# A rebuilt prologue: first mixing weights on VectorE, float32 products for the first pair, and another order of the first steps

## The chip, the cores and the metric

The kernel runs on one NeuronCore of a Trainium2 chip. Its engines work from queues of their own and wait for each other by semaphores: TensorE (PE in the rows; PEld is its weight load), VectorE (DVE), ScalarE (ACT), GpSimd (POOL) and SyncE (SP), which only issues DMA transfers here. ScalarE issues transfers too. The metric is the device time of one execution in microseconds, lower being better; it is given as the median of several runs.

## What is computed

For 32 batch rows of 64 channels by 1024 positions:

```python
h = gelu(cond @ W0 + b0); h = gelu(h @ W1 + b1)
att = softmax(h @ W2 + b2)                       # (32, 8)
agg_w = einsum('bk,koi->boi', att, weight)       # a 64x64 mixing matrix per batch row
y = einsum('boi,bih->boh', agg_w, x) + (att @ bias_k)[:, :, None]
Q, K, V = y*q_bind, y*k_bind, y*v_bind           # 4 heads of 256
attn = where(causal, sigmoid(4 * Q @ K.T / 16), 0)
x = x + attn @ V
c = conv1d(x, 9 taps, 4 groups) + cond @ c_weight.T + fside
q = c @ Wq.T; scores = q @ keys.T                # 64 experts, the 16 best, softmax over them
z = (c @ A.T) * gate                             # 512 columns, 8 per expert
x = x + 2 * z @ B.T
```

## The kernel before

A pair is two batch rows, 128 partitions by 1024 columns; there are 16, named p0 to p15 here and (0, 0), (0, 1), (1, 0), ... in the code. All engines run the same `step(a, c, f)`: pair `a` is in the attention phase, `c` (the pair before it) in the convolution, `f` (two before) in the experts. The first four steps are written out, with `is_first` and `is_second` branches; a loop does the rest.

A pair's way: `y_product` on TensorE (mixing weights `wt_sb` by x), `y_out` on VectorE adds the bias (`yT`), `bind_k` on GpSimd makes `kT`, `scores` on TensorE, tanh on ScalarE (`th`), `masked` on VectorE (`attnT`), `m_product` on TensorE (weights `wn_sb`), whose result ScalarE and VectorE split in `m_hi` and `m_lo`, and `attn_x` on TensorE, 12 products of m with x (`x_hi`, `x_lo`). `attn_out` and `residual` on VectorE make `x1_sb`, SP regroups it by eight transfers into `xg`, `conv` on TensorE follows, `conv_out` gives `c_sb`, then `c_hi` (ScalarE), `c_lo` (GpSimd), `z_product`, the router chain on VectorE (a copy of the route product's result, then maxima, gate, `zg`), `turn`, `zt_hi` and `zt_lo`, `out_product`, `final` on VectorE and a store.

Products of z and out are made in three passes on rounded parts: `a_hi`, `a_lo`, `b_hi` and `b_lo` are made once, in the prologue, from `raw`, an area that a and then b are loaded into. y, scores, m and the convolution run on plain float32.

The prologue makes `att` by three small products and a softmax, then the mixing matrices of all 32 rows in both orders of axes (`wk_t`, `wk_n`) by four products of 512 columns on 32 rows of weights (L880), which are copied to `agg_sb`, sent to the diagonal blocks of `wt_sb` and `wn_sb` for the first four rows (L336), and stored to `agg_t` and `agg_n` (L344), from which later pairs load theirs (L293). `keep_busy` makes products of ones that nothing reads.

Order on each queue is that of the code. On SP, the loads of p2 (L293, L283) stand after the stores of the mixing matrices and a wait for their landing, and ahead of `regroup(p0)` (L312).

## Time and profile before

| | |
|---|---|
| median of 3 runs | 376.75 us (376.06 to 377.6) |
| the profiled execution | 377.46 us, span 375.7 us |
| TensorE | 357.7 us busy, 95% |
| VectorE, ScalarE, GpSimd | 224.3, 84.3 and 114.8 us busy |
| chain that ended last | TensorE 80% of the span |
| store of the output, 256 KB | lands 2.0 us after its issue (median) |
| regroup transfer, 64.5 KB | lands 2.6 us after its issue (median) |

Busy shares are means over the whole span. The kernel has a prologue, in which x, weights and a and b arrive and the first pairs run, and a regular part of one pair after another; a stage has to be read from its own stretch of the timeline. The speed of TensorE shows in the length of equal groups of products as well as in the granted clock.

### The profile page before, as it was taken

The numbers are of one execution on the slowest core, as the hardware profiler recorded it, in microseconds if no ns is written. First come the engines' busy times: TensorE is split into PE (matmuls) and PEld (weight loads), VectorE is DVE, ScalarE is ACT, GpSimd is POOL, SyncE is SP. The second block draws the span as 40 slices with busy tenths as digits, with TensorE's granted clock in tenths as the row PEclk, the third lists the DMA queues.
The fourth block names the chain that finished last, engine by engine and source line by source line (L and its number), as shares of the span: only waits on it lengthen the run. The fifth ranks groups of instructions, "written<-read, shape, count | busy, mean of one in ns | idle before, by whom it ended". The sixth has DMA issues, their size and how long they took to land.

```text
span 375.7 us, 7922 instructions
## 1 busy us (share of the span) xinstructions
PE 357.7 (95%) x2831; PEld 326.4 (87%) x2831; DVE 224.3 (60%) x591; ACT 84.3 (22%) x162; POOL 114.8 (31%) x89
## 2 busy tenths in 40 slices
PE   6977779999999999999999999999999999999996
PEld 5466768898999999898989999998989899998984
DVE  0486777565574947555665749475656657493642
ACT  4412422213030302222130303022121303030210
POOL 6044033242424042242424240422424242402110
PEclk9999899999999999999999999999999999999999
DMA  8556424151423325151514224241515142312302
GB/s 278 210 161 247 113 51 85 53 136 36 124 51 109 70 73 114 70 119 42 134 28 140 48 96 82 73 114 70 119 42 135 26 146 43 90 22 70 45 28 85
DMA packets 34767, 35.48 MB, mean 94 GB/s; under 512 B 8440, under 2 KB 27040, under 8 KB 34720
## 3 DMA queue, kind: packets, MB, share of 16 engines
q1 hardware_dynamic: 33408, 30.22, 30.9%
q10 hardware_dynamic: 1344, 5.06, 3.7%
q8 instruction: 9, 0.15, 0.2%
q14 instruction: 6, 0.05, 0.0%
HBM read 17.22 MB, written 9.46 MB: 71 GB/s over the span
## 4 chain that ended last, share of the span: by engine, by line
PE 80%; DVE 2%; DMA 1%; SPq 1%; POOL 1%; ACT 0%; issue 0%; DVEq 0%
PE ps_c L945 15%; PE ps_z L995 8%; PE ps_z L1000 8%; PE ps_z L996 8%; PE ps_z L963 7%; PE ps_z L976 7%; PE ps_z L964 7%; PE ps_y L898 6%; PE ps_y L931 5%; PE ps_s L912 3%; PE ps_t L984 2%; PE ps_s L920 2%; DMA xg<-x_sb 1%; PE ps_t L971 1%; POOL c_lo L451 1%; SPq L293 1%
## 5 line engine op out<-in xcount | busy, mean ns | idle before, releaser
L451 POOL TENSOR_TENSOR c_lo<-c_sb,c_hi 128x1024 fp32r<-128x1024 f32 x16 | 38.5, 2407 | 151.1 <-ACT c_hi L559 151.1
L963 PE MATMUL ps_z<-a_hi,c_hi 128*128 128x264 f32 x240 | 64.1, 300 | 2.5 <-ACT c_hi L559 2.5
L945 PE MATMUL ps_c<-toep_sb,xg 128*128 128x128 f32 x512 | 63.9, 278 | 0.6 <-DMA xg<-x_sb 0.6
L945 PEld LDWEIGHTS ps_c<-toep_sb,xg 128*128 128x128 f32 x512 | 59.7, 191 | 1.9 <-DMA xg<-x_sb 1.0
L964 PE MATMUL ps_z<-a_lo,c_hi 128*128 128x264 f32 x240 | 60.6, 283 | 0.0
L437 POOL TENSOR_TENSOR kT<-yT,qk 128x512 f32<-128x512 f32 x32 | 32.7, 1042 | 87.7 <-DVE yT L658 87.7
L792 DVE TENSOR_TENSOR o_sb<-ps_z,x_sb 128x512 f32<-128x512 f32 x32 | 22.1, 692 | 62.4 <-PE ps_z L1000 62.4
L995 PE MATMUL ps_z<-b_hi,zt_hi 128*128 128x512 f32 x128 | 51.0, 398 | 0.8 <-ACT zt_hi L552 0.8
L996 PE MATMUL ps_z<-b_lo,zt_hi 128*128 128x512 f32 x128 | 50.2, 392 | 0.0
L963 PEld LDWEIGHTS ps_z<-a_hi,c_hi 128*128 128x128 f32 x240 | 45.3, 189 | 2.7 <-issue 2.7
L964 PEld LDWEIGHTS ps_z<-a_lo,c_hi 128*128 128x128 f32 x240 | 45.3, 189 | 0.0
L445 POOL TENSOR_TENSOR x_lo<-x_sb,x_hi 128x1024 fp32r<-128x1024 f32 x16 | 38.1, 2383 | 3.4 <-ACT x_hi L514 3.4
L1000 PE MATMUL ps_z<-b_hi,zt_lo 128*128 128x512 f32 x128 | 35.1, 395 | 0.0
L976 PE MATMUL ps_z<-a_hi,c_lo 128*128 128x264 f32 x240 | 34.2, 285 | 0.2 <-POOL c_lo L451 0.2
L677 DVE COPY rs<-ps_t 128x64 f32<-128x64 f32 x16 | 3.6, 225 | 47.8 <-PE ps_t L971 47.8
L898 PEld LDWEIGHTS ps_y<-wt_sb,x_sb 128*128 128x128 f32 x240 | 30.6, 201 | 1.4
L976 PEld LDWEIGHTS ps_z<-a_hi,c_lo 128*128 128x128 f32 x240 | 31.1, 188 | 0.4 <-POOL c_lo L451 0.4
L521 ACT ACTIVATE q_sb<-ps_z 128x16 f32<-128x16 f32 x15 | 2.8, 184 | 126.6 <-PE ps_z L976 126.6
L898 PE MATMUL ps_y<-wt_sb,x_sb 128*128 128x128 f32 x240 | 31.0, 285 | 0.0
L995 PEld LDWEIGHTS ps_z<-b_hi,zt_hi 128*128 128x128 f32 x128 | 24.1, 188 | 6.3 <-DVE o_sb L792 1.0
L1000 PEld LDWEIGHTS ps_z<-b_hi,zt_lo 128*128 128x128 f32 x128 | 24.0, 188 | 5.8
L772 DVE SCALAR_TENSOR_TENSOR r_sb<-ps_y,cvec,vb 128x256 f32<-128x256 f32 x64 | 26.6, 478 | 3.4 <-DMA vb<-vb_d 1.8
(134 smaller groups left out, 536.4 us busy)
## 6 DMA issues: line engine op xcount, KB each, us to landing
xg<-x_sb SPq DMA_DIRECT2D x128, 64.5 KB, 2.6
x_sb<-in_x SPq DMA_DIRECT2D x16, 512.0 KB, 3.5
out<-o_sb SPq DMA_DIRECT2D x32, 256.0 KB, 2.0
raw<-in_a_t ACTq DMA_DIRECT2D x4, 528.0 KB, 8.9
bias_bc<-bias_d SPq DMA_DIRECT2D x16, 128.0 KB, 2.9
raw<-in_b_t ACTq DMA_DIRECT2D x4, 512.0 KB, 7.2
toep_sb<-in_toep ACTq DMA_DIRECT2D x1, 512.0 KB, 10.7
agg_t<-c_sb SPq DMA_DIRECT2D x4, 128.0 KB, 3.7
```

The lines of the kernel that those rows point to most:

```text
L437: nc.gpsimd.tensor_tensor(kT[:, tiles], yT[:, tiles], qk[:, tiles].unsqueeze(2).to_broadcast([P, 4, P]), ALU.mult).then_inc(k_rdy, 1)
L445: nc.gpsimd.tensor_tensor(x_lo[:], x_sb[par][:], x_hi[:].bitcast(F32), ALU.subtract).then_inc(xlo_rdy, 1)
L451: nc.gpsimd.tensor_tensor(c_lo[:], c_sb[:], c_hi[:].bitcast(F32), ALU.subtract).then_inc(clo_rdy, 1)
L772: nc.vector.scalar_tensor_tensor(out=r_sb[:, h, :], in0=ps_y[h // 2][:, (h % 2) * HD:(h % 2 + 1) * HD], scalar=cvec[:, h:h + 1], in1=vb[:, ...
L898: last = nc.tensor.matmul(y_banks(pair)[j][:, k * P:(k + 1) * P], x_sb[par][:, h, half * P:(half + 1) * P], wt_sb[par][:], start=True, sto ...
L945: last = nc.tensor.matmul(ps_c[j][:, g * P:(g + 1) * P], xg[:, j, g, k:k + M], toep_sb[:, g, k, :], start=(k == 0), stop=(k == 1))
L963: nc.tensor.matmul(bank, c_hi[:, q, :], a_hi[:, q, cols], start=(q == 0), stop=False)
L964: nc.tensor.matmul(bank, c_hi[:, q, :], a_lo[:, q, cols], start=False, stop=False)
L976: last = nc.tensor.matmul(bank, c_lo[:, q, :], a_hi[:, q, cols], start=False, stop=(q == Q - 1))
L995: nc.tensor.matmul(ps_z[j][:], zt_hi[:, k, :], b_hi[:, k, cols], start=(k == 0), stop=False)
L996: nc.tensor.matmul(ps_z[j][:], zt_hi[:, k, :], b_lo[:, k, cols], start=False, stop=False)
L1000: last = nc.tensor.matmul(ps_z[j][:], zt_lo[:, k, :], b_hi[:, k, cols], start=False, stop=(k == NT - 1))
```

## The change

The names p0, p1, ... are those of above. What it does:

- p0's two mixing matrices are made by VectorE (`pair_weights`): a new input `pair_w` holds, for every partition, the eight candidate weights of each entry; it is multiplied by p0's `att` and reduced over the eight. p1's and all others come from the general products, which now use all 128 rows (`CS`), two of 256 columns per `agg`, and stand behind p0's y, scores, m product and m-by-x products.
- z and out of p0 are one pass on unrounded float32 (`z_first` on `c_sb` and `a_raw`, `out_first` on `zt0` and `b_raw`); `a_raw` and `b_raw` are areas of their own. The splits of a and b move later: a_low(0), (1) to p1's step, a_low(2), (3) and b_low(0), (1) behind p2's attn_out, b_low(2), (3) one step further.
- `x_hi` and `x_lo` have two buffers, and GpSimd makes both parts for p0 and p1 at the start (`x_split`).
- p1's y product and y_out stand behind p0's residual path; p0's convolution is split around p1's m product as in the later steps; the fill products are gone, and `keep_warm` puts a few in the first chain.
- the zero areas are made by VectorE; `pack_m` goes on SP's queue and has 128 rows (332 KB instead of 273), ScalarE's loads of a come after its first table load, b's are issued after p0's m product.
- ScalarE issues the second half of p0's regroup; SP sends `wn_sb` of p1 and stores `agg_n` behind the first half and ahead of p2's loads.

TensorE, from p0's y product to the first m-by-x product, before (`agg` are the rows with `att`, of which before has none here):

```order
L898 MATMUL ps_y<-wt_sb,x_sb 128x128 x8
L912 MATMUL ps_s<-yT,kT 64x64 x16
L898 MATMUL ps_z<-wt_sb,x_sb 128x128 x8
L920 MATMUL ps_s<-attnT,wn_sb 128x256
L931 MATMUL ps_y<-x_hi,m_hi 128x256
```

and in the changed kernel:

```order
L1007 MATMUL ps_y<-wt_sb,x_sb 128x128 x8
L987 MATMUL ps_z<-pm,att 128x256 x2
L1023 MATMUL ps_s<-yT,kT 64x64 x16
L987 MATMUL ps_z<-pm,att 128x256 x2
L1034 MATMUL ps_s<-attnT,wn_sb 128x256
L987 MATMUL ps_c<-pm,att 128x256 x2
L1046 MATMUL ps_y<-x_hi,m_hi 128x256
```

The y product of p1 has left this stretch, three pairs of general products have come in. TensorE, from p1's scores to its first m-by-x product, before:

```order
L912 MATMUL ps_s<-yT,kT 64x64 x16
L850 MATMUL ps_t<-ones 128x128 x6
L920 MATMUL ps_s<-attnT,wn_sb 128x256
L850 MATMUL ps_t<-ones 128x128 x4
L931 MATMUL ps_y<-x_hi,m_hi 128x256
```

and in the changed kernel, from the last general products on:

```order
L987 MATMUL ps_c<-pm,att 128x256 x2
L1007 MATMUL ps_z<-wt_sb,x_sb 128x128 x8
L1023 MATMUL ps_s<-yT,kT 64x64 x16
L1063 MATMUL ps_c<-toep_sb,xg 128x128 x8
L1034 MATMUL ps_s<-attnT,wn_sb 128x256
L1063 MATMUL ps_c<-toep_sb,xg 128x128 x8
L1046 MATMUL ps_y<-x_hi,m_hi 128x256
```

p1's y product now stands here, and p0's convolution lies around p1's m product in the place of the fill. SP, around the loads of p2 (`wt_sb<-agg_t` to `x_sb<-in_x`), before:

```order
L344 DMA agg_t<-c_sb 32x1024 [waits cond_dve,cond_act]
L344 DMA agg_t<-c_sb 32x1024 x3
L344 DMA agg_n<-o_sb 32x1024 x4
L347 DMA vb<-vb_d 128x1024 [waits vb_out]
L293 DMA wt_sb<-agg_t 64x64 [waits m_mm,scratch_out]
L293 DMA wt_sb<-agg_t 64x64
L293 DMA wn_sb<-agg_n 64x64 x2
L283 DMA x_sb<-in_x 128x1024 [waits x1_rdy]
L312 DMA xg<-x_sb 128x1x129 [waits x1_rdy]
```

and in the changed kernel:

```order
L346 DMA agg_t<-c_sb 32x1024 x4
L329 DMA xg<-x_sb 128x1x129 [waits x1_rdy]
L329 DMA xg<-x_sb 128x1x129 x3
L342 DMA wn_sb<-o_sb 64x1x64 [waits agg_rdy1]
L342 DMA wn_sb<-o_sb 64x1x64
L346 DMA agg_n<-o_sb 32x1024 x4
L310 DMA wt_sb<-agg_t 64x64 [waits m_mm,scratch_out1,scratch_out0]
L310 DMA wt_sb<-agg_t 64x64
L310 DMA wn_sb<-agg_n 64x64 x2
L300 DMA x_sb<-in_x 128x1024 [waits x1_rdy]
```

The regroup (`xg`), p1's `wn_sb` and the stores of `agg_n` now stand ahead of p2's loads. VectorE, behind p2's last conv_out (of p1) up to p3's y_out, in the changed kernel; before, this place has attn_out, final, residual and y_out alone:

```order
L825 TENSOR_TENSOR c_sb<-ps_c,bias_bc 128x8x64
L855 SCALAR_TENSOR_TENSOR r_sb<-ps_y,cvec,vb 128x256 x4
L716 TENSOR_TENSOR a_lo<-a_raw,a_hi 128x1056 x2
L721 TENSOR_TENSOR b_lo<-b_raw,b_hi 128x1024 x2
L878 TENSOR_TENSOR o_sb<-ps_z,x_sb 128x512 x2
L867 TENSOR_TENSOR x_sb<-r_sb,x_sb 128x4x128 x2
L734 TENSOR_TENSOR yT<-ps_y,bias_bc 128x512 x2
```

and one step later, where before has zt_lo, conv_out, attn_out and final:

```order
L844 TENSOR_TENSOR zt_lo<-ps_t,zt_hi 128x512
L825 TENSOR_TENSOR c_sb<-ps_c,bias_bc 128x8x64
L721 TENSOR_TENSOR b_lo<-b_raw,b_hi 128x1024 x2
L855 SCALAR_TENSOR_TENSOR r_sb<-ps_y,cvec,vb 128x256 x4
L878 TENSOR_TENSOR o_sb<-ps_z,x_sb 128x512
```

The four low parts and then two more stand ahead of the final sums and of attn_out. The core of the diff:

```diff
+            sp.dma_start(pm[:], pack_m).then_inc(pm_in, 16)
             load_pair((0, 0))
+            sp.dma_start(wk0[:].rearrange("p f s k -> p (f s k)"), pair_w).then_inc(wk0_in, 16)
             load_pair((0, 1))
             sp.wait_ge(v_rows_rdy, 1)
             sp.dma_start(vb_d, v_rows[:]).then_inc(vb_out, 16)
             sp.wait_ge(vb_out, 16)
             sp.dma_start(vb[:].rearrange("p h d -> p (h d)"), vb_d.rearrange("(a c) p -> a (c p)", a=1).to_broadcast([P, D])
                          ).then_inc(vb_in, 16)
...
+            sp.wait_ge(bias_sb_rdy, 1)
+            sp.dma_start(bias_d, bias_sb[:].rearrange("b k s -> b (k s)")).then_inc(bias_out, 16)
+            sp.wait_ge(bias_out, 16)
+            load_bias((0, 1))
+            sp.dma_start(bias_bc[0][:, :, 1, :], bias_d[0:2, S:2 * S].rearrange("(a b) s -> a b s", a=1)
+                         .to_broadcast([P, 2, S])).then_inc(bias_in[0], 16)
+            sp.wait_ge(zeros, 1)
+            sp.wait_ge(agg_rdy[0], 2)
+            agg_pair(0, wt_sb, wt_in)
+            agg_store(0, agg_t)
...
+                if is_first(c):
+                    regroup(c)
+                    sp.wait_ge(agg_rdy[1], 2)
+                    agg_pair(1, wn_sb, wn_in)
+                    agg_store(1, agg_n)
+                    for form in range(2):
+                        sp.wait_ge(scratch_out[form], CH * 16)
                 if nxt is not None:
                     load_weights(nxt)
                     load_pair(nxt)
...
+            def x_split(par):
+                pool.wait_ge(x_in[par], 16)
+                nc.gpsimd.tensor_copy(x_hi[par][:], x_sb[par][:]).then_inc(xhi_rdy, 1)
+                pool.wait_ge(bind_dve, 8)
+                pool.wait_ge(xhi_rdy, 1 + par)
+                nc.gpsimd.tensor_tensor(x_lo[par][:], x_sb[par][:], x_hi[par][:].bitcast(F32),
+                                        ALU.subtract).then_inc(xlo_rdy, 1)
+            x_split(0)
+            x_split(1)
...
+            a_load(0)
+            a_load(1)
+            a_load(2)
...
+            def agg_out(form, j):
+                act.wait_ge(agg_mm, 2 * form + j + 1)
+                bank = (ps_z, ps_c)[form][j]
+                nc.scalar.activation(agg_sb[form][:, j * 512:(j + 1) * 512], bank[:],
+                                     ACT.Copy).then_inc(agg_rdy[form], 1)
...
-                if a is not None:
+                if a is not None and not is_first(a) and not is_second(a):
                     x_high(a)
                 if is_first(a):
-                    for i in range(PIECES):
-                        b_load(i)
+                    a_high(0)
+                    a_high(1)
+                    agg_out(0, 0)
+                if is_first(c):
+                    regroup_second(c)
                 if f is not None:
                     query_out(f)
                     router_exp(f)
                 if a is not None:
                     scores_tanh(a)
+                if is_first(a):
+                    agg_out(0, 1)
+                if a is not None:
                     m_out(a)
-                if is_second(a):
+                if is_first(a):
+                    agg_out(1, 0)
+                    for i in range(PIECES):
+                        b_load(i)
+                    agg_out(1, 1)
+                if is_first(c):
+                    a_high(2)
+                    a_high(3)
+                if f is not None:
+                    zt_high(f)
+                if c is not None and not is_first(c):
+                    conv_high(c)
+                if is_first(f):
                     for i in range(PIECES):
                         b_high(i)
-                if f is not None:
-                    zt_high(f)
-                if c is not None:
-                    conv_high(c)
...
+            def pair_weights(form, dst, done):
+                nc.vector.tensor_tensor(wk_prod[form], wk0[:, form],
+                                        ps_c[1][:, 0:NK].unsqueeze(1).to_broadcast([P, S, NK]),
+                                        ALU.mult).then_inc(wk_step, 1)
+                dve.wait_ge(wk_step, form + 1)
+                for lo in (0, S):
+                    nc.vector.reduce_sum(dst[0][lo:lo + S, lo:lo + S], wk_prod[form][lo:lo + S],
+                                         AX.X).then_inc(done, 1)
+            dve.wait_ge(wk0_in, 16)
+            dve.wait_ge(cond_mm, 4)
+            pair_weights(0, wt_sb, wt0_rdy)
...
+                if is_first(pair):
+                    dve.wait_ge(bias_in[0], 16)
+                    dve.wait_ge(wt_in[1], 32)
+                    dve.wait_ge(scratch_out[0], CH * 16)
...
-                if is_first(c):
-                    dve.wait_ge(consts, 2)
                 if c is not None:
                     residual(c)
-                if a is not None and not is_second(a):
+                if a is not None:
                     y_out(a)
+                if is_first(a):
+                    pair_weights(1, wn_sb, wn0_rdy)
+                    dve.wait_ge(const_step, 11)
                 if f is not None:
                     router(a, f)
                 elif a is not None:
                     bias_mask(a, 1)
                 if is_last(f):
                     final((f[0], 0), 1)
+                if is_second(a):
+                    a_low(0)
+                    a_low(1)
                 if a is not None:
                     masked(a)
-                if is_first(a):
-                    y_out((0, 1))
-                    dve.wait_ge(consts, 2)
-                if c is not None and not is_first(c):
+                if c is not None:
                     conv_out(c, 0)
                 if a is not None:
                     m_low(a)
-                if f is not None:
+                if f is not None and not is_first(f):
                     zt_low(f)
-                if c is not None and not is_first(c):
+                if c is not None:
                     conv_out(c, 1)
+                if is_second(f):
+                    b_low(2)
+                    b_low(3)
                 if is_first(a):
                     dve.wait_ge(vb_in, 16)
                 if a is not None:
                     attn_out(a)
-                if is_first(c):
-                    for i in range(PIECES):
-                        b_low(i)
-                    dve.wait_ge(scratch_out, 2 * CH * 16)
-                    dve.wait_ge(wt_in[1], 32)
-                    dve.wait_ge(wn_in[1], 32)
-                    conv_out(c, 0)
-                    conv_out(c, 1)
+                if is_first(f):
+                    a_low(2)
+                    a_low(3)
+                    b_low(0)
+                    b_low(1)
...
+            def agg(form, j):
+                bank = (ps_z, ps_c)[form][j]
+                pe.wait_ge(cond_dve, 6)
+                pe.wait_ge(bias0_rdy, 1)
+                if form == 1:
+                    pe.wait_ge(wn0_rdy, 2)
+                for s in range(2):
+                    last = nc.tensor.matmul(bank[:, s * SW:(s + 1) * SW],
+                                            att16[:, (2 * j + s) * CH:(2 * j + s + 1) * CH, :]
+                                            .rearrange("r c b -> r (c b)"),
+                                            pm[:, cm[("wk_t", "wk_n")[form]]], start=True, stop=True)
+                last.then_inc(agg_mm, 1)
...
+            def z_first(part):
+                pe.wait_ge(c_rdy, 2)
+                cols = slice(part * ZW, (part + 1) * ZW)
+                for q in range(Q):
+                    pe.wait_ge(a_in[q * PIECES // Q], 16)
+                    last = nc.tensor.matmul(z_banks((0, 0))[part][:, 0:ZW], c_sb[:, q, :], a_raw[:, q, cols],
+                                            start=(q == 0), stop=(q == Q - 1))
+                    if part == 0 and q == ROUTER_AT[0]:
+                        query_turn((0, 0))
+                    if part == 0 and q == ROUTER_AT[1]:
+                        route_product((0, 0))
+                last.then_inc(z_mm, 1)
+            def out_first(j):
+                pe.wait_ge(zhi_rdy, 1)
+                for k in range(NT):
+                    pe.wait_ge(b_in[k], 16)
+                    last = nc.tensor.matmul(ps_z[j][:], zt0[:, k, :], b_raw[:, k, j * 512:(j + 1) * 512],
+                                            start=(k == 0), stop=(k == NT - 1))
+                last.then_inc(o_mm, 1)
...
             def step(a, c, f):
+                if is_first(f):
+                    z_first(1)
                 if a is not None and not is_second(a):
                     y_product(a)
                 if is_first(f):
-                    pe.wait_ge(a_lo_rdy, PIECES)
-                if f is not None:
+                    z_first(0)
+                elif f is not None:
+                    if is_second(f):
+                        pe.wait_ge(a_lo_rdy, PIECES)
                     z_product(f)
...
+                if is_first(a):
+                    agg(1, 1)
+                    y_product((0, 1))
+                if is_second(f):
+                    pe.wait_ge(b_lo_rdy, PIECES)
                 if is_first(f):
-                    pe.wait_ge(b_lo_rdy, PIECES)
-                if f is not None:
+                    out_first(0)
+                    out_first(1)
+                elif f is not None:
                     out_product(f, 0)
-                if f is not None and (a is not None or is_last(f)):
-                    out_product(f, 1)
+                    if a is not None or is_last(f):
+                        out_product(f, 1)
...
+        "pair_w": np.tile(np.stack([wk.transpose(2, 1, 0), wk.transpose(1, 2, 0)], 1).reshape(S, 2 * S * NK), (2, 1)),
```

## Rows read from the trace of the kernel before

**Rows 1.** The windows view of two stretches: busy time and count by engine, granted TensorE clock, DMA share, GB/s.

```profile
core 0: us, PE busy (x) PEld busy (x) DVE busy (x) ACT busy (x) POOL busy (x), PEclk, DMA share, GB/s
41.00:42.00 1.00, 1.00 (x7) 1.00 (x6) 0.44 (x2) 0.95 (x3) 0.00 (x0) 0.50 0.94 341
73.10:94.49 21.39, 20.77 (x174) 19.30 (x173) 12.94 (x35) 4.46 (x9) 6.80 (x4) 1.00 0.31 84
```

**Rows 2.** The timeline of TensorE, 18 to 75 us: start, length, what; in brackets idle before.

```profile
18.36 3.76 PE L898 MATMUL ps_y<-wt_sb,x_sb 128*128 128x128 f32 x16
24.47 2.12 PE L912 MATMUL ps_s<-yT,kT 128*64 128x64 f32 x32 [2.35 <-POOL kT L437]
30.09 0.90 PE L920 MATMUL ps_s<-attnT,wn_sb 128*128 128x256 f32 x2
34.23 1.15 PE L912 MATMUL ps_s<-yT,kT 128*64 128x64 f32 x32
40.01 0.67 PE L920 MATMUL ps_s<-attnT,wn_sb 128*128 128x256 f32 x2 [3.09 <-DVE attnT L725]
48.16 1.95 PE L898 MATMUL ps_y<-wt_sb,x_sb 128*128 128x128 f32 x16
52.64 0.37 PE L963 MATMUL ps_z<-a_hi,c_hi 128*128 128x264 f32 x1 [2.52 <-ACT c_hi L559]
57.45 0.33 PE L971 MATMUL ps_t<-pp,qT_sb 128*128 128x64 f32 x2
63.34 0.67 PE L920 MATMUL ps_s<-attnT,wn_sb 128*128 128x256 f32 x2 [0.75 <-DVE attnT L725]
67.50 0.39 PE L995 MATMUL ps_z<-b_hi,zt_hi 128*128 128x512 f32 x1
73.10 1.95 PE L898 MATMUL ps_y<-wt_sb,x_sb 128*128 128x128 f32 x16
74.80 0.37 PE L963 MATMUL ps_z<-a_hi,c_hi 128*128 128x264 f32 x1
82.91 2.05 PE L945 MATMUL ps_c<-toep_sb,xg 128*128 128x128 f32 x16 [0.62 <-DMA xg<-x_sb]
```

**Rows 3.** The DMA issues at 1, 2, 26 and 77 us: size, us to landing.

```profile
x_sb<-in_x SPq DMA_DIRECT2D x1, 512.0 KB, 6.3
...
x_sb<-in_x SPq DMA_DIRECT2D x1, 512.0 KB, 8.4
...
agg_n<-o_sb SPq DMA_DIRECT2D x2, 128.0 KB, 6.4
...
x_sb<-in_x SPq DMA_DIRECT2D x1, 512.0 KB, 3.8
xg<-x_sb SPq DMA_DIRECT2D x1, 64.5 KB, 5.3
```

**Rows 4.** The timeline of VectorE, 28 to 69 us.

```profile
28.37 0.42 DVE L733 TENSOR_REDUCE cvec<-cprod 128x4 f32<-128x256 f32 x1
36.31 2.72 DVE L784 TENSOR_TENSOR x_sb<-r_sb,x_sb 128x512 f32<-128x512 f32 x2
45.59 4.62 DVE L637 TENSOR_TENSOR b_lo<-raw,b_hi 128x1024 fp32r<-128x1024 f32 x4
51.32 1.28 DVE L784 TENSOR_TENSOR x_sb<-r_sb,x_sb 128x512 f32<-128x512 f32 x2
67.07 1.66 DVE L772 SCALAR_TENSOR_TENSOR r_sb<-ps_y,cvec,vb 128x256 f32<-128x256 f32 x4
```

**Rows 5.** The timeline of GpSimd, 6 to 71 us.

```profile
6.11 0.61 POOL L427 CAST m_lo<-x_sb 128x512 fp32r<-128x512 f32 x1
23.37 2.04 POOL L437 TENSOR_TENSOR kT<-yT,qk 128x512 f32<-128x512 f32 x2 [16.10 <-DVE yT L658]
35.53 2.35 POOL L445 TENSOR_TENSOR x_lo<-x_sb,x_hi 128x1024 fp32r<-128x1024 f32 x1 [3.38 <-ACT x_hi L514]
68.23 2.41 POOL L451 TENSOR_TENSOR c_lo<-c_sb,c_hi 128x1024 fp32r<-128x1024 f32 x1 [8.32 <-ACT c_hi L559]
```

**Rows 6.** The timeline of SP, which issues transfers: start, time to issue, what.

```profile
39.47 5.14 SPq L312 DMA_DIRECT2D xg<-x_sb  x8
51.82 1.13 SPq L293 DMA_DIRECT2D wt_sb<-agg_t  x2
```

377 lines of the change are left out of this document (205 added, 172 removed).

## The prediction

> **What bounds the kernel now.** I read first the stages, then TensorE's timeline, then the engines it waits for. The work goes in 16 pairs of batch rows; pair n is called p0, p1, p2, ... here. From p3's y product at 73.10 us on, TensorE is busy 20.8 of 21.4 us [rows 1]: there a pair costs about 21 us and no edit of a prologue changes that. Everything before 73.10 is prologue. So the question is one date: when does TensorE start p3's y product, and when p4's (94.49)?
>
> In the timeline of TensorE [rows 2] the reader is to see the gaps and two speeds. The same 16 instructions of a y product take 3.76 us at 18.36 and 1.95 at 48.16: the first is the slow clock level (1.2 GHz), the second the fast one (2.4), though the granted clock reads 1.00 in both stretches. At 41 to 42 us the record itself shows 0.50, after an idle time of 3.09 us; after one of 2.52 us (before 52.64) the speed stays high [rows 1, 2]. The prologue's waits are: y product of p0 only at 18.36; scores of p0 at 24.47 behind GpSimd's kT; p1's m product at 40.01 behind VectorE; z product of p0 at 52.64 behind the rounding of c.
>
> **The change, part by part.** Times below are dates in the profiled execution, whose own time is 377.46 us, 0.71 above the median of 376.75.
>
> *Start.* The warm-up products no longer wait for the masks and the 8 of them start near 1.1 us; first real product at 4.6 instead of 5.2. This 0.6 us does not decide: next is data. The mixing weights of p0 are now a product and two reductions on VectorE, from the added `pair_w` (512 KB). On SP's queue ahead of it stand 225, 332 (`pack_m`, grown and moved here) and 512 KB. Before, x of p0, with 737 KB of that queue up to its end, landed at 1.3 + 6.3 = 7.6, and 512 KB more at 1.7 + 8.4 = 10.1, so 2.5 us per 512 KB while ScalarE's queue loads too [rows 3]. Hence x of p0 at 7.6 + 332 KB (1.6 us) = 9.2, `pair_w` at 11.7, less 0.7 because ScalarE's loads start 1.3 us later and take half the rate: 11.0; x of p1 at 13.5. No row shows the VectorE product and the reductions: the nearest are 0.42 us for a reduction of 256 columns and 0.64 for an operation of 512 [rows 4]; for 512 columns I take 0.7 each, 2.1 in all (bounds 1.3 and 3). **y of p0 at 13.2** (12 to 15) against 18.36.
>
> *p0's attention.* y slow, 3.8 us: 17.0. GpSimd now also rounds x and makes its low parts for both pairs ahead of kT. For p1 that starts at 13.5: cast 1.2 (twice the 0.61 of half the columns) and low part 2.4, so GpSimd is free at 17.1, kT 1.02 each: 19.2 [rows 5]. First general mixing product (two of 256 columns, 1.8 us slow) fits under it. Scores end at 20.6. Then tanh 0.4, mask 0.4, m product at 21.55 against 30.09: the y product of p1 (3.8 us) is now behind it. The second general product (0.9 fast) is hidden by the tanh and mask. ScalarE's m_hi waits for one copy of such a product (0.6): 22.2 to 23.0; VectorE's m_lo to 23.9; p0's m-by-x products end at 25.2 against 34.2. The clock: before, the 32 small score products take 2.12 us at 24.47 and 1.15 at 34.23, and the m product in between, at 30.09, 0.90 where 0.67 is usual, so the level rose some 6 to 7 us after the work resumed at 24.47; here work runs almost without a gap from 13.2, so I take the fast level from 20 on. **Gain here 9.0.**
>
> *From p0's products to x1.* attn_out 1.66 us, ending 1.1 after the products; residual 1.28 without GpSimd beside it (2.72 with it) [rows 4], and none is beside it here: x1 of p0 at 27.6 against 39.0. **Gain 11.4.** All that follows hangs on this date by two paths.
>
> *Path of TensorE.* y of p1 (waits for weights sent at 22.2, 26.0 to 27.8) is no longer early: its y_out now stands behind the residual, 27.6 to 28.9; kT to 30.35; scores to 30.95. Then the regroup: four transfers each on SP (0.64 us to issue [rows 6]) and ScalarE, landed 2.6 us after issue in the median (the table); the last of SP's is issued at 29.6 and lands at 32.5 with the loads of b beside it. The first half of p0's convolution ends at 33.2. VectorE has put two a_low ahead of the mask (1.2 us each by b_low, four in 4.62 [rows 4]): bias masks to 30.4 (held by kT), a_low to 32.9, mask to 33.35. The two weights of p1 for m are issued at 30.2 to 31.4 and land by 33.5. Three paths meet: m product at 33.5, second half of the convolution to 35.8, m-by-x to 37.3, and the new z_first(1) needs no c_hi, so no 2.5 us wait: 8 products of 264 columns. Price: y has 0.2125 us per 128 columns at the fast level (1.70 for 8, 73.10 to 74.80), so 0.44 each, 3.5 in all: **done at 40.8**.
>
> *Path of SP.* p2's y also needs x of p2. On SP behind the regroup: 2 weights (1.2), 4 stores of the general weights (2.3), their landing (6.4 when beside loads [rows 3], 2.0 for an undisturbed store of the output (the table); b is in by then, I take 2.3), 4 weight loads (two take 1.13 [rows 6], so 2.4 in all), then x (landed 3.8 after issue [rows 3]). 30.2 + 1.2 + 2.3 + 2.3 + 2.4 + 3.8 = 42.2; with 0.3 for the gaps between **42.5**. So SP ends last by 1.7 us, and y of p2 starts at 42.5 against 48.16. An idle time of 1.7 stays under the 2.52 that kept the speed.
>
> *p2 to p3.* y 1.7, five of eight products of z_first(0) 2.2, router's product at 46.6. From there to the m product it took 5.9 us (57.45 to 63.34) by the VectorE chain [rows 2]; the same now: 52.5. TensorE's own work in between is 4.2 (three z products, scores, half a convolution), so 1.7 us are idle where it was 0.75. Turn, half convolution and m-by-x: 4.2 us as from 63.34 to 67.5. out_first: 8 products of 512 columns at 0.85: 6.8 against 5.6 before; z_first as a whole 7.0 against 5.8 before. So float32 costs 2.4 us in work, and buys the removal of c_hi, c_lo and of the splits of a and b from the path. p3's y at 52.5 + 4.2 + 6.8 = 63.5 less 0.4 for a shorter wait of the bias mask on GpSimd: **63.1 against 73.10, gain 10.0**.
>
> *Given back in the next pair.* The splits are not gone. After p2's attn_out VectorE does a_low(2), a_low(3), b_low(0), b_low(1): 4.8 us, held besides by GpSimd's c_lo. The two `final` of p0 come 1.2 us later relative to p3's y than they did, and behind them SP stores, loads and regroups p2: its convolution, which waited 0.62 us with a landing of 5.3 (x beside it 3.8) [rows 3], waits 1.8 if the landing is that long again and not at all if it is 3.3: I take +0.5. Then b_low(2), b_low(3) stand between conv_out and attn_out of p2/p3: 1.15 us each after conv_out, which ends 1.0 us after the m-by-x products start; these last 1.5. out_product waits for both: 1.0 + 2.3 + 0.1 - 1.5 = 1.9 to 2.0 idle. **Sum: 10.0 - 0.5 - 2.0 = 7.5.** 377.46 - 7.5 = 369.96; on the median 369.25.
>
> A page on this: row and rule meet at b_low(3). A residual begun at 36.31 took 2.72 us, not 1.28; x_lo lay on GpSimd to 37.88, and the two halves, 1.28 us without a hold, ended 1.15 after that [rows 4, 5]. The Trainium skill, "SBUF — State Buffer", on the shared port pair, states that the one of the two engines that starts first holds the pair for the whole instruction and the other blocks; the trace agrees. Its result, where GpSimd is first, is the first rival.
>
> **The rivals.** (1) *GpSimd first.* c_lo starts at 68.23, 1.18 us after conv_out ended (67.05, where attn_out's first row stands) [rows 4, 5]; b_low(2) ends after 1.16. If c_lo (2.4 us) gets in ahead of b_low(3), out_product waits 4.4 instead of 2.0: gain 5.1, 371.7. For: a tie within 0.02 us. Against: b_low(3) is queued already.
> (2) *The clock falls.* From 27.8 to 33.5 TensorE works in pieces. If it goes slow there, 3.4 us (41.0 to 44.3 before) run at half rate: 1.7 us, and with a slow p0 part up to 3.5. Gain 4 to 6, 371.8. For: 3.09 idle did it before. Against: no single gap here is above 1.5.
> (3) *Data come earlier.* If `pair_w` and x of p1 land 1.5 to 3 us sooner, or the fast level is there before p0's y, everything up to p3 moves: gain 9.5 to 10.5, 366.7.
> (4) *Waits only move.* The three paths that meet at 33.5 and SP's chain each slip by 2 us and the second pair gives back 4.4: gain under 1.9, 376.
> (5) *Slower: SP's queue.* The general weights' store for wn is now in the middle of SP's chain, and x of p2 behind its landing. If ScalarE's b loads and regroup are still in flight, each store lands after 6.4 and the regroup after 5.3 [rows 3], and TensorE stands idle over 3 us, so the clock falls too (1.7). p2's y is then at 48 + 1.7, nothing is gained, and the 2.4 us of float32 work and 2.5 given back make it 379. It decides from x of p2 landing after about 48.3 (42.5 + 7.5 - 1.7); for slower by over 0.5% after 50. Against: b's 2 MB, issued from 23.7, are 5 to 6 us of transfer, by half of the 2.5 us per 512 KB that two queues had.
> That the change does not do what it says (p0's weights still late) is the case of y of p0 after 17; it is part of (4).
>
> **How the numbers follow.** Forecast 0.50 (gain 5.8 to 9.3); (1) 0.17; (2) 0.10; (3) 0.11; (4) 0.07; (5) 0.05. A measurement of this kernel tells about 0.5%, 1.9 us, from no change: faster 0.88, same 0.07, slower 0.05. The range leaves out (5), most of (4) and the tail of (3): 366.2 to 374.5.
>
> **What would show it.** Right: y of p0 at 12 to 15 us, x1 of p0 ready near 27.6, y of p2 behind DMA of x and not behind z_first, p3's y near 63, idle of about 2 us behind VectorE's b_lo before the out product of p1, then pairs of 21 us. Wrong: `pair_w` not the gate of y of p0; kT of p0 not behind GpSimd's x_lo of p1; a stretch with granted clock 0.50 after 20 us; p4's y later than 90.

## The result, and the profile after

The changed kernel takes 374.56 us (median of 10 runs, 373.34 to 375.72) against 376.62 for the kernel before (10 runs, 375.85 to 377.88): ratio 0.9945, interval 0.9931 to 0.9959. It is faster by 2.1 us; 7.5 were forecast. The profiled execution took 374.31 us (span 372.6), 3.15 less than that of before.

The timeline of TensorE in the changed kernel; the rows answer to [rows 2]:

```profile
14.37 3.69 PE L1007 MATMUL ps_y<-wt_sb,x_sb 128*128 128x128 f32 x16 [2.40 <-DVE wt_sb L700]
21.92 0.67 PE L1034 MATMUL ps_s<-attnT,wn_sb 128*128 128x256 f32 x2 [0.21 <-DVE attnT L801]
26.52 1.95 PE L1007 MATMUL ps_z<-wt_sb,x_sb 128*128 128x128 f32 x16
30.18 0.69 PE L1023 MATMUL ps_s<-yT,kT 128*64 128x64 f32 x16 [1.71 <-POOL kT L470]
31.08 0.78 PE L1023 MATMUL ps_s<-yT,kT 128*64 128x64 f32 x16 [0.22 <-POOL kT L470]
35.18 3.55 PE L1063 MATMUL ps_c<-toep_sb,xg 128*128 128x128 f32 x16 [3.32 <-DMA xg<-x_sb]
38.57 0.60 PE L1034 MATMUL ps_s<-attnT,wn_sb 128*128 128x256 f32 x2
42.24 3.72 PE L1090 MATMUL ps_z<-a_raw,c_sb 128*128 128x264 f32 x16
45.80 1.95 PE L1007 MATMUL ps_y<-wt_sb,x_sb 128*128 128x128 f32 x16
66.62 1.95 PE L1007 MATMUL ps_y<-wt_sb,x_sb 128*128 128x128 f32 x16
84.39 0.50 PE L1148 MATMUL ps_z<-b_hi,zt_hi 128*128 128x512 f32 x1 [1.73 <-DVE b_lo L721]
90.09 1.95 PE L1007 MATMUL ps_y<-wt_sb,x_sb 128*128 128x128 f32 x16
100.21 2.05 PE L1063 MATMUL ps_c<-toep_sb,xg 128*128 128x128 f32 x16 [0.90 <-DMA xg<-x_sb]
```

Down to p1's y (26.52) it runs nearly to plan. Then TensorE waits 3.32 us for p0's regroup, and the first half of p0's convolution takes 3.55 us where 2.0 is usual. p3's y starts at 66.62 (73.10 before, gain 6.5); at p4's y 4.4 are left, at p5's (115.19 before, 111.77 after) 3.4.

The DMA view of the changed kernel, issues of two stretches (23 to 27 us, 28 to 30.6), as in [rows 3]:

```profile
b_raw<-in_b_t ACTq DMA_DIRECT2D x4, 512.0 KB, 8.1
...
xg<-x_sb SPq DMA_DIRECT2D x4, 64.5 KB, 6.4
xg<-x_sb ACTq DMA_DIRECT2D x4, 64.5 KB, 7.2
```

The windows view of the same time, as in [rows 1]:

```profile
28.00:30.00 2.00, 0.47 (x5) 0.27 (x3) 2.00 (x4) 0.00 (x0) 1.01 (x2) 1.00 1.02 410
31.00:32.00 1.00, 0.78 (x16) 0.59 (x16) 0.97 (x2) 0.09 (x1) 0.03 (x1) 0.76 1.03 418
32.00:38.00 6.00, 2.82 (x13) 2.82 (x14) 2.65 (x5) 0.29 (x1) 0.00 (x0) 0.50 0.76 232
```

The DMA engines are full (share 1.02), with b's 2 MB and the four stores of `agg_t` (128 KB each, issued from 23.7), while the regroup's 64.5 KB pieces stand among them. The last of b's four loads, issued at 25.0, landed 10.4 us later, at 35.4. The granted clock falls within 31 to 32, while TensorE is at the second half of p1's scores (31.08 to 31.86) and before its wait for the regroup begins, and is 0.50 from 32 to 38.

VectorE and GpSimd in the changed kernel, between p2's attn_out and p1's out product ([rows 4, 5] answer to them):

```profile
60.90 4.22 DVE L716 TENSOR_TENSOR a_lo<-a_raw,a_hi 128x1056 fp32r<-128x1056 f32 x2
65.04 2.35 DVE L721 TENSOR_TENSOR b_lo<-b_raw,b_hi 128x1024 fp32r<-128x1024 f32 x2
67.31 1.27 DVE L878 TENSOR_TENSOR o_sb<-ps_z,x_sb 128x512 f32<-128x512 f32 x2
81.98 2.35 DVE L721 TENSOR_TENSOR b_lo<-b_raw,b_hi 128x1024 fp32r<-128x1024 f32 x2
```

```profile
60.46 2.37 POOL L484 TENSOR_TENSOR c_lo<-c_sb,c_hi 128x1024 fp32r<-128x1024 f32 x1 [8.29 <-ACT c_hi L608]
83.24 3.35 POOL L484 TENSOR_TENSOR c_lo<-c_sb,c_hi 128x1024 fp32r<-128x1024 f32 x1 [8.32 <-ACT c_hi L608]
```

At 60.46 GpSimd was first and a_low took 4.22 for two; at 83.24 VectorE's b_low was first and GpSimd's pass took 3.35.

### The profile page after: what moved, and what is told of

Its sections match the earlier page's. It is cut to its first block, busy times and chain, and to the rows that moved or that the text cites. A ratio compares the mean times of both kernels' runs of the same rounds, so it can differ in the third digit from the quotient of the medians.

```text
span 372.6 us, 7900 instructions
## 1 busy us (share of the span) xinstructions
PE 352.9 (95%) x2805; PEld 321.0 (86%) x2805; DVE 228.2 (61%) x601; ACT 83.5 (22%) x165; POOL 112.3 (30%) x84
## 4 chain that ended last, share of the span: by engine, by line
PE 83%; DVE 7%; DMA 6%; issue 2%; SPq 1%; ACT 0%; DVEq 0%
PE ps_c L1063 15%; PE ps_z L1148 8%; PE ps_z L1153 8%; PE ps_z L1149 7%; PE ps_y L1007 7%; PE ps_z L1120 7%; PE ps_z L1121 7%; PE ps_z L1129 6%; PE ps_y L1046 6%; PE ps_s L1023 3%; DMA xg<-x_sb 3%; DMA wk<-in_pair_w 3%; PE ps_s L1034 2%; PE ps_z L1103 2%; PE ps_t L1137 2%
## 5 line engine op out<-in xcount | busy, mean ns | idle before, releaser
L1120 PE MATMUL ps_z<-a_hi,c_hi 128*128 128x264 f32 x224 | 60.0, 300 | 0.0
L1121 PE MATMUL ps_z<-a_lo,c_hi 128*128 128x264 f32 x224 | 56.6, 284 | 0.0
L1148 PE MATMUL ps_z<-b_hi,zt_hi 128*128 128x512 f32 x120 | 47.9, 399 | 2.5 <-DVE b_lo L721 1.7
L1149 PE MATMUL ps_z<-b_lo,zt_hi 128*128 128x512 f32 x120 | 47.1, 392 | 0.0
L1121 PEld LDWEIGHTS ps_z<-a_lo,c_hi 128*128 128x128 f32 x224 | 42.3, 189 | 0.0
L1120 PEld LDWEIGHTS ps_z<-a_hi,c_hi 128*128 128x128 f32 x224 | 42.3, 189 | 0.1
L1007 PEld LDWEIGHTS ps_y<-wt_sb,x_sb 128*128 128x128 f32 x240 | 30.6, 201 | 4.8 <-issue 3.6
L478 POOL TENSOR_TENSOR x_lo<-x_sb,x_hi 128x1024 fp32r<-128x1024 f32 x14 | 33.4, 2382 | 0.0
L1153 PE MATMUL ps_z<-b_hi,zt_lo 128*128 128x512 f32 x120 | 32.9, 395 | 0.0
L1129 PE MATMUL ps_z<-a_hi,c_lo 128*128 128x264 f32 x224 | 31.8, 284 | 0.0
L1129 PEld LDWEIGHTS ps_z<-a_hi,c_lo 128*128 128x128 f32 x224 | 29.0, 188 | 0.0
## 6 DMA issues: line engine op xcount, KB each, us to landing
xg<-x_sb SPq DMA_DIRECT2D x124, 64.5 KB, 2.5
```

Of the source, the lines that this page charges most:

```text
L478: nc.gpsimd.tensor_tensor(x_lo[par][:], x_sb[par][:], x_hi[par][:].bitcast(F32), ALU.subtract).then_inc(xlo_rdy, 1)
L1007: last = nc.tensor.matmul(y_banks(pair)[j][:, k * P:(k + 1) * P], x_sb[par][:, h, half * P:(half + 1) * P], wt_sb[par][:], start=True, sto ...
L1120: nc.tensor.matmul(bank, c_hi[:, q, :], a_hi[:, q, cols], start=(q == 0), stop=False)
L1121: nc.tensor.matmul(bank, c_hi[:, q, :], a_lo[:, q, cols], start=False, stop=False)
L1129: last = nc.tensor.matmul(bank, c_lo[:, q, :], a_hi[:, q, cols], start=False, stop=(q == Q - 1))
L1148: nc.tensor.matmul(ps_z[j][:], zt_hi[:, k, :], b_hi[:, k, cols], start=(k == 0), stop=False)
```

## The experiments

Theory A: b's loads, issued at 23.5 to 26.0 us, delay the regroup, and the clock falls; together they cost the 3.5 us by which p3's y is late. Rival B: the late `pair_w` (landed 12.1, forecast 11.0). Rival C: the low parts of a and b. The kernels ran in six groups, each on one chip with the kernel before beside it: e1 to e4, e5 to e7, e8 to e10, e11 and e12, e13 and e14, and e15. The median of before lay between 376.17 and 377.02 in these groups, so a difference of a few tenths between kernels of two groups says nothing. Each median is of 5 to 10 executions. The dates are those of the profiled execution, and "conv" is the first half of p0's convolution, start and length; where a row of the timeline parts it in two, only the start stands.

| kernel | median, us | ratio to before | y p0 | y p1 | conv p0 | m p1 | y p2 | m p2 | y p3 | y p4 |
|---|---|---|---|---|---|---|---|---|---|---|
| changed kernel | 374.56 | 0.993 to 0.996 | 14.37 | 26.52 | 35.18, 3.55 | 38.57 | 45.80 | 55.60 | 66.62 | 90.09 |
| e1 | 371.70 | 0.985 to 0.989 | 14.24 | 27.30 | 32.11, 2.25 | 34.46 | 42.66 | 52.57 | 63.60 | 87.05 |
| e2 | 373.30 | 0.989 to 0.994 | 14.96 | 28.93 | 36.52, 1.95 | 38.31 | 45.55 | 55.35 | 66.38 | 90.44 |
| e3 | 379.01 | 1.004 to 1.008 | 15.00 | 27.22 | 36.57 | 41.57 | 51.72 | 61.54 | 72.56 | 96.01 |
| e4 | 375.12 | 0.992 to 0.997 | 15.13 | 27.22 | 35.49, 3.78 | 39.07 | 46.74 | 56.55 | 67.57 | 91.02 |
| e5 | 372.33 | 0.988 to 0.993 | 12.11 | 24.04 | 32.37, 3.66 | 35.86 | 43.10 | 52.91 | 63.93 | 87.38 |
| e6 | 371.99 | 0.988 to 0.994 | 14.15 | 27.33 | 32.50 | 34.92 | 44.16 | 54.06 | 65.10 | 87.50 |
| e7 | 373.78 | 0.991 to 0.994 | 11.80 | 27.10 | 34.45, 3.78 | 38.02 | 45.38 | 56.35 | 67.38 | 89.79 |
| e8 | 372.42 | 0.986 to 0.991 | 12.36 | 29.59 | 35.86, 2.05 | 38.21 | 45.51 | 55.31 | 66.34 | 89.79 |
| e9 | 372.78 | 0.988 to 0.993 | 11.79 | 26.95 | 31.75, 2.05 | 34.11 | 41.41 | 51.21 | 62.23 | 85.70 |
| e10 | 370.02 | 0.981 to 0.989 | 11.70 | 28.14 | 32.95, 2.05 | 34.84 | 42.07 | 52.00 | 63.03 | 85.30 |
| e11 | 373.45 | 0.991 to 0.995 | 12.03 | 24.11 | 29.47, 3.45 | 32.76 | 39.99 | 52.44 | 65.09 | 88.54 |
| e12 | 373.37 | 0.991 to 0.995 | 11.99 | 23.91 | 29.43, 3.27 | 32.54 | 39.77 | 52.22 | 64.90 | 87.16 |
| e13 | 371.99 | 0.986 to 0.991 | 11.67 | 26.22 | 31.41, 3.63 | 34.88 | 42.11 | 53.88 | 66.51 | 88.46 |
| e14 | 372.68 | 0.983 to 0.991 | 12.09 | 24.58 | 29.75, 2.66 | 32.25 | 39.49 | 54.02 | 66.00 | 88.91 |
| e15 | 372.14 | 0.983 to 0.990 | 11.75 | 26.49 | 31.30, 2.05 | 33.19 | 40.42 | 50.27 | 61.30 | 83.70 |

A profiled execution need not lie at the median: e9's took 369.88 and e15's 367.58, the shortest of their six each, and e8's 374.19 and e2's 374.52, the longest. Runs of e15 alone went from 367.58 to 373.04, those of e1 from 371.10 to 372.69.

### b's loads

**e1: b's loads early.**

```diff
             act.dma_start(toep_sb[:], toep).then_inc(toep_in, 16)
+            for i in range(PIECES):
+                act.dma_start(b_raw[:, i], b_t[:, i]).then_inc(b_in[i], 16)
...
-                    for i in range(PIECES):
-                        b_load(i)
```

> The changed kernel with ScalarE's four loads of b issued at 11 us, right behind the Toeplitz load, instead of at 23.5. Theory D (the regroup of p0, landed 6.0 to 7.6 us after its issue, lies behind b on the 16 DMA engines; this holds p0's convolution to 35.18 and lets the clock fall): the regroup lands 2.5 to 3.3 us after issue, the first convolution starts at 31 to 32 us, the granted clock stays 1.00 there, p2's y comes at 42 to 43 instead of 45.8, p3's y near 63.3 instead of 66.6, and the median is 3 to 3.5 us under the changed kernel's 374.56, near 371.3 (ratio to before 0.986). Rival S (what holds p2's y is SP's chain of stores and loads, x of p2 landed at 44.9): p2's y comes no earlier than 44.5, and the median gains at most 1 us. Rival V (VectorE's two a_low ahead of the mask hold p1's m product at 33.5 anyway): m product at 34, gain 2 at most against the 3.5.

371.70 us, 2.9 under the changed kernel. Its DMA issues at 28 to 31 us:

```profile
xg<-x_sb SPq DMA_DIRECT2D x4, 64.5 KB, 3.1
xg<-x_sb ACTq DMA_DIRECT2D x4, 64.5 KB, 2.9
```

With b in, the same eight transfers land in half the time, TensorE has no wait for them, and p3's y and p4's y stand at 63.60 and 87.05: the forecast's dates were 63.1 and 87.0. Theory A holds in its first part. Two other things moved with it: p1's y waited 0.68 us, and the gap ahead of p1's scores was 1.26 us in place of 1.71, with the clock at 1.00 from 20 us on.

**e3: b's loads behind ScalarE's half of the regroup.**

```diff
                     regroup_second(c)
+                    for i in range(PIECES):
+                        b_load(i)
...
-                    for i in range(PIECES):
-                        b_load(i)
```

> The changed kernel with the four loads of b issued by ScalarE right behind its half of p0's regroup (from 31 us) instead of ahead of it. Theory D: the regroup lands in 2.5 to 3.3 us and the convolution starts at 31 to 32 with the fast clock, as in the kernel with b early; but b (5 us of transfer from 32 on) now lies beside wn of p1, the stores of agg_n and x of p2, so these land up to 4 us later: p2's y at 44 to 46, median between 372 and 375. If it is as good as b early (371.3), contention with SP's later chain does not count; if the convolution still starts near 35, the loads of b were not what delayed the regroup.

379.01 us, slower than before. Most pieces of the regroup landed in 2.5 to 3.4 us, but the slowest took 5.3 and held the last quarter of that convolution half for 2.04 us; then the next small transfer in line, 16 KB of p1's weights, held TensorE, and the clock fell to 0.50 (38 to 46 us):

```profile
36.57 0.71 PE L1063 MATMUL ps_c<-toep_sb,xg 128*128 128x128 f32 x4 [2.04 <-DMA xg<-x_sb]
41.57 1.22 PE L1034 MATMUL ps_s<-attnT,wn_sb 128*128 128x256 f32 x2 [4.29 <-DMA wn_sb<-o_sb]
42.58 3.62 PE L1063 MATMUL ps_c<-toep_sb,xg 128*128 128x128 f32 x16
```

So it is not only what stands ahead of the regroup in its queue that counts, but what is in flight beside whatever TensorE waits for next.

### The clock

**e2: 12 products of ones between p1's scores and p0's convolution**, in the changed kernel.

```diff
+                if is_second(a):
+                    keep_busy(12)
                 if c is not None:
                     conv(c, 0, G)
```

> The changed kernel with 12 products of ones between p1's scores and p0's convolution, in the 3.3 us in which TensorE waits; nothing else moves. If the fall of the clock to 0.50 at 31 to 38.8 us comes from the idle time and costs by itself, the first convolution still starts at 35.2 (the regroup lands as late), but takes 1.8 to 2.0 us instead of 3.55, p3's y comes 1.7 us earlier (64.9) and the median is 1.5 us lower, 373.0. If the clock matters only together with the landing: no more than 0.5 us. If the level has fallen before the fill begins (0.76 at 31 us), the fill itself runs slow and the convolution starts later than 35.5: 0 or a loss.

373.30 us in the median, 1.3 under the changed kernel, with ranges that overlap (372.74 to 374.52 against 373.34 to 375.72). The convolution starts late (36.52), but takes 1.95 us in place of 3.55, and the granted clock is 1.00 from 30 to 40. So the fallen clock is 1.3 us by the medians and 1.6 by the rows, out of the 3.5. The profiled execution does not show the gain in its dates (p3's y 66.38, 64.9 expected): it began p0's y 0.6 us late and waited 1.54 ahead of p1's y.

The fall in the changed kernel is not brought about by the wait for the regroup: the clock is down before that wait begins, and in e11, below, it falls though no such wait comes (0.50 from 30 to 32, first half 3.45 us). Both have idle times of 1.71 and 0.22 us between p1's y and the end of its scores. e4 has the same gaps and fell only within the wait (0.56 from 33 to 34). e1, e2 and e9, whose first gap was 1.26 or 1.27, kept the fast level.

### The start, and the port that VectorE and GpSimd share

**e4: the four loads of a behind the bias_sb copy.**

```diff
-            a_load(0)
...
+            for i in range(PIECES):
+                a_load(i)
             act.dma_start(toep_sb[:], toep).then_inc(toep_in, 16)
```

> The changed kernel with all four loads of a issued at 11 us ahead of the Toeplitz load, instead of from 1.1 us on; b stays. It measures what the data of p0's y cost: pair_w landed at 12.1 with half of the rate gone to a. Expected: pair_w lands near 8, VectorE starts p0's weights at 8.6, p0's y at 10.9 instead of 14.4, and everything up to x1 of p0 moves by 3 to 3.5 us. The late regroup landing and the fallen clock stay (6 to 7 us, 3.5 us of convolution), so the median moves by the same 3 to 3.5: 371.3. Rival: SP's chain or the landing of a at p0's z holds it: under 1.5 us.

375.12 us, no gain, though `pair_w` landed at 8.1 in place of 12.1. VectorE in e4, and GpSimd:

```profile
6.46 0.98 DVE L671 TENSOR_TENSOR bqk_t<-bqk_t,pp 128x24 f32<-128x24 f32 x1
7.96 0.15 DVE L681 TENSOR_REDUCE lgs<-lg 32x1 f32<-32x8 f32 x1
8.14 2.16 DVE L683 TENSOR_SCALAR lg<-lg,lgs 32x8 f32<-32x8 f32 x1
12.82 1.39 DVE L698 TENSOR_REDUCE wt_sb<-zg 64x64 f32<-64x512 f32 x2
```

```profile
6.37 1.04 POOL L454 CAST x_hi<-x_sb 128x1024 fp32r<-128x1024 f32 x1 [2.06 <-DMA x_sb<-in_x]
7.95 2.34 POOL L457 TENSOR_TENSOR x_lo<-x_sb,x_hi 128x1024 fp32r<-128x1024 f32 x1 [0.54 <-DVE qk L675]
11.41 2.34 POOL L457 TENSOR_TENSOR x_lo<-x_sb,x_hi 128x1024 fp32r<-128x1024 f32 x1
```

x of p0 had landed early too, so GpSimd's passes lay beside the softmax: a tensor_scalar on 256 numbers (the row at 8.14), 0.22 us in the changed kernel, took 2.16 and ended with x_lo at 10.3. The reductions beside the second x_lo kept their 1.39. The Trainium skill, "SBUF — State Buffer", section "Who interferes with whom", says that a tensor_scalar can enter a two-port mode and then contends with GpSimd, and that a tensor_reduce does not; these rows agree.

**e5: e4, with GpSimd's passes behind att_rep.**

```diff
+            pool.wait_ge(cond_dve, 5)
             x_split(0)
             x_split(1)
```

> Edit, against the changed kernel: all four loads of a behind the bias_sb copy, as in e4_a_late, and GpSimd's four passes over x (x_split of p0 and p1) wait for VectorE's att_rep. It tests why e4_a_late gained nothing though pair_w landed 4.0 us earlier (8.1 against 12.1). Theory (GpSimd's passes over x fell beside VectorE's softmax and held it): in e4_a_late one operation on 32x8 elements begun at 8.14 took 2.16 us and ended with GpSimd's x_lo at 10.3, and one of 128x24 took 0.98 beside the cast. With GpSimd behind att_rep both are back at about 0.2, att_rep is done near 9.2, y of p0 starts at 12 to 12.6 (15.13 in e4_a_late, 14.37 in the changed kernel), x1 of p0 is ready about 2 us earlier. b's loads still stand in the regroup's way, so most of it arrives at y of p3: 64.5 to 65.5, median 372.3 to 373.3. Rival 1 (another cause of the late att_rep, such as the softmax's own chain): the 32x8 operation is still about 2 us, y of p0 at 15, median 375. Rival 2 (y of p0 is not the date that counts, because the b loads set the regroup's landing): y of p0 at 12.3 but convolution of p0 still at 35, median 374.5 to 375.

372.33 us, 2.8 under e4 and 2.2 under the changed kernel; the 32x8 operation is back at 0.22 us, y of p0 stands at 12.11 and p3's y at 63.93. So rival B is real as well, but only with GpSimd's passes out of the softmax's way; the convolution still waits 2.89 us for the regroup beside b and runs slow (32.37, 3.66).

### The low parts

**e6: e1, with the low parts spread**: a_low(0) behind the att copy, a_low(1), (2) ahead of p2's y_out, a_low(3), b_low(0) behind p2's attn_out, b_low(1), (2) behind the first final, b_low(3) behind p3's y_out; ScalarE's high parts earlier.

> Edit, against e1_b_early: the same work in another order: VectorE's eight low parts of a and b are spread over the idle times of p1's to p3's steps (one a_low per place, b_low(3) behind y_out of p3) in place of four in a row behind p2's attn_out and two ahead of the next one; ScalarE's high parts come earlier to feed them. e1_b_early took 371.7. Theory (give-back: the low parts in a row delay final and with it the next regroup, and b_low holds attn_out and the out product): the wait of 1.72 us ahead of p1's out product and that of 1.15 ahead of p3's convolution go, the stretch from y of p3 to y of p4 shrinks from 23.45 to 21.3 to 21.6, and to y of p5 43.0 against 45.4; median 369.0 to 370.0. Rival (the moved low parts hold VectorE in p1's and p2's own steps, where x1, m and the router wait for it): y of p3 comes 1 to 2 us later than 63.6 and what is saved behind it is lost ahead of it; median 371 to 372.

371.99 us, no gain over e1. The wait ahead of p1's out product is gone, and y of p3 to y of p4 takes 22.4 in place of 23.45. But y of p2 already came 1.5 us later than in e1, having waited 1.83 us for x of p2 (0.73 there), whose load SP issued 1.2 us later. And p3's m product now waits 1.46 us, behind this row of VectorE in e6, while x_lo runs on GpSimd from 71.94 to 74.32:

```profile
72.41 1.98 DVE L740 TENSOR_TENSOR bm<-mask_ts,bias_bc 64x64 f32<-64x64 f32 x1
```

### All together

**e7: a and b moved, the passes late, low parts spread, SP's bias block ahead of its load of `vb`** (a broadcast of 512 KB), **x of p2 ahead of the stores of agg_n.**

> All the edits that the trace points to, in one kernel: loads of a behind the v_rows copy, GpSimd's passes over x behind att_rep, loads of b on ScalarE's queue ahead of the regroup but behind the first agg copy, the bias block on SP ahead of vb, x of p2 on SP ahead of agg_n's stores, and the low parts spread as in e6_low_parts. Theory (the three terms add: early pair_w 2 us, undisturbed regroup 3 us, no give-back 2 us): y of p0 at 12.3, convolution of p0 at 30, y of p3 at 61 to 62, y of p4 at 82.5 to 83.5, median 366 to 368. Rival (they do not add, since SP's chain of the general weights and x of p2 sets y of p2 whatever p0 does): y of p0 at 12.3 but y of p2 at 42 as in e1_b_early, y of p4 at 84.5 to 85, median 369 to 370. If both this one and e6_low_parts are near 369, the second holds.

373.78 us. y of p0 at 11.80, but `vb`, now issued at 17.2 beside b, landed 10.3 us later, and p0's attn_out waited 5.51 us for it; the regroup was issued at 30.6. Neither expectation fits: one reordering of mine put a new transfer into b's shadow, by which I mean the time in which b's loads are in flight.

**e8: e5, with b's loads right behind toep's** (the edits of e1 and e5 in one kernel).

> Edit, against e5_split_late (372.33 us): the loads of b right behind toep's on ScalarE's queue, issued near 13.7 us, as e1_b_early has them. It tests whether the two terms add: the early y of p0 (12.11 in e5_split_late) and the undisturbed regroup (e1_b_early). Theory (they do): y of p0 12.1, convolution of p0 at 29.5 to 30 (32.37 and slow in e5_split_late) at the fast level, m of p1 at 31.5 to 32.5 (35.86), y of p2 at 40 to 41 (43.10), y of p3 61 to 62, median 369 to 370.5. Rival 1 (the DMA engines are simply full: 6.5 MB have to be in before p0 gets out): the bias block and p1's general weights now stand behind b as in e1_b_early, y of p1 starts only at 26 to 27 and everything is where e1_b_early has it, median 371.5. Rival 2 (SP's chain takes over at y of p2): x of p2 lands after 42, median 371 to 372.

372.42 us; the two gains do not add. It is rival 1 in kind, though later than it said (26 to 27): y of p1 starts only at 29.59. The row names no releaser; y of p1 needs p1's two weights, 16 KB each, issued at 20.5 behind b, and they are the likely cause:

```profile
29.59 3.75 PE L1003 MATMUL ps_z<-wt_sb,x_sb 128*128 128x128 f32 x16 [4.62 <-issue]
```

**e9: e8, with SP's loads of p2's wt_sb and x ahead of the stores of agg_n.**

```diff
                     agg_pair(1, wn_sb, wn_in)
+                    sp.wait_ge(scratch_out[0], CH * 16)
+                    load_weights(nxt, (0,))
+                    load_pair(nxt)
                     agg_store(1, agg_n)
...
```

> Edit, against e8_b_early_too: on SP, p2's wt_sb load from agg_t and its x load stand ahead of the stores of agg_n; only wn_sb's load waits for agg_n's landing. So y of p2 no longer hangs on that store. Theory (SP's chain ends last ahead of y of p2): x of p2 is issued 4 to 5 us sooner, near 33, y of p2 follows z_first(1) without a wait, 1 us or more before that of e8_b_early_too, median 368 to 369.5. Rival (SP's chain has slack by now, TensorE is busy up to y of p2): y of p2 at the same date within 0.3 us, median the same within 0.4.

372.78 us, no difference from e8 in the median. x of p2 was issued at 31.08 and y of p2 followed z_first(1) without a wait, as it had in e8: the rival holds, TensorE was the later of the two. (y of p2 stands 4.1 us earlier than in e8 since y of p1 came 2.6 us sooner in this execution and the clock did not fall; both are decided ahead of the place that the edit changes.)

**e10: e9, with the low parts spread, but b_low(3) ahead of attn_out.**

> Edit, against e9_x2_first: low parts spread, with one b_low left ahead of p3's attn_out and none behind y_out: a_low(0) ahead of p1's mask, a_low(1), (2) ahead of p2's y_out, a_low(3), b_low(0) behind p2's attn_out, b_low(1), (2) behind the first final, b_low(3) ahead of attn_out of p3; ScalarE's high parts earlier. In e6_low_parts the wait of 1.72 us ahead of p1's out product had gone, but one of 1.46 had come ahead of p3's m product, where GpSimd's x_lo held VectorE's bias mask for 1.98. Theory (b_low behind y_out was at fault): out wait 0.3 to 0.8, m product of p3 waits 0.4 or less, y of p3 to y of p4 21.8 to 22.3 (23.45 in the changed kernel's family), median 1.0 to 1.5 under e9_x2_first. Rival (final and the stores are late anyway, and p3's convolution waits the longer for its regroup): y of p4 earlier by 1, y of p5 the same, median the same within 0.4.

370.02 us, 2.8 under e9 and 4.5 under the changed kernel: the lowest median of all, though its executions (369.09 to 373.03) overlap those of e9 (369.88 to 373.89). The out wait is 0.58, that of p3's m product 0.49, y of p3 to y of p4 22.3. p3's convolution still waits 1.07, so by p5's y only 0.2 us of the two profiled executions' difference is left; the medians' 2.8 us is more than that, and its rest is not settled.

This execution also shows a price of the late a: ScalarE's first two high parts of a stand ahead of the tanh of p0's scores, the first waited 5.86 us for a's data (until 16.92), and p0's m product came 1.4 us later than in e9:

```profile
20.73 0.77 PE L1035 MATMUL ps_s<-attnT,wn_sb 128*128 128x256 f32 x2 [1.87 <-DVE attnT L800]
```

**e11: e9, with b's loads behind p1's m copies (33 us).**

> Edit, against e9_x2_first (372.78 us): the loads of b on ScalarE's queue behind p1's m copies, near 33 us, in place of 13.7; out_first reads b only near 54. In e8_b_early_too and e9_x2_first b's 2 MB stood in the way of p1's two weights (issued at 20.5, y of p1 only at 29.6 and 27.0, idle 4.6 and 2.9 us), as they stand in the regroup's way in the changed kernel. Theory (whatever small transfer TensorE waits for is late while b's loads are in flight, so b has to go where nothing small is waited for): y of p0 11.8, y of p1 at 23.1 to 24.1 without a wait, regroup landed in 2.5 to 3.5 us, convolution of p0 at 29.4 to 30, m of p1 31.5 to 32.2, z_first(1) 35 to 36, y of p2 38.5 to 39.5 (43.10 in e5_split_late), y of p3 59.3 to 60.5, median 367.5 to 369. Rival 1 (the b loads now hold p1's regroup and p2's weights): convolution of p1 waits 2 us or more and m of p2 too, y of p3 at 62 as in e9_x2_first, median 370 to 371. Rival 2 (the clock: a TensorE stretch between 24 and 35 is slow as in e5_split_late): conv of p0 takes 3.6 and not 2.0 us, 1.5 to 2 us lost, median 369.5 to 370.5.

373.45 us. y of p1 came without a wait and the convolution started at 29.47, as expected. Its first half took 3.45 us at granted clock 0.50, which is rival 2, so m of p1 (32.76) and y of p2 (39.99) came some 0.5 us after the expected dates, y of p2 still 3.1 us before e5. Then `bias_bc` of p2, issued at 39.6 and landed at 44.1 in b's shadow, held VectorE, and the clock fell once more. VectorE and the windows in e11:

```profile
44.21 1.29 DVE L735 TENSOR_TENSOR yT<-ps_y,bias_bc 128x512 f32<-128x512 f32 x2 [5.23 <-DMA bias_bc<-bias_d]
47.34 2.15 DVE L743 TENSOR_TENSOR bm<-mask_ts,bias_bc 64x64 f32<-64x64 f32 x1
```

```profile
50.00:52.00 2.00, 0.00 (x0) 0.00 (x0) 1.76 (x8) 0.00 (x0) 0.00 (x0) 1.00 0.00 0
53.00:54.00 1.00, 1.00 (x6) 1.00 (x5) 0.68 (x2) 0.76 (x2) 0.00 (x0) 0.50 0.00 0
```

**e12: e11 with the low parts spread as in e10.**

> Edit, against e11_b_late: the low parts spread as in e10_spread (which took 370.02 us against 372.78 of e9_x2_first), b's high parts staying where they are. Theory (give-back by b_low ahead of attn_out, 1.1 us in e10_spread, independent of the loads): y of p3 to y of p4 22.2 to 22.4 against 23.45, out wait of p1 0.6 against 1.7, y of p5 0.2 to 1 us sooner than in e11_b_late, median 0.3 to 1.2 under e11_b_late. Rival (what the out wait gives back, p3's convolution waits the longer for its regroup, 0.82 in e9_x2_first and 1.07 in e10_spread): y of p5 the same within 0.3, median the same within 0.4.

373.37 us, the same within what can be told; 22.3 from p3's y to p4's again, and in the profiled executions 1.0 us less up to p5's y, which the medians do not show. The same spreading gave 2.8 us in the median on e9 and 0.1 here, so what rival C is worth stays open; the rows show about 1 us.

**e13: e12, with that bias load ahead of the wait for agg_n's landing.**

```diff
                     agg_store(1, agg_n)
+                    load_bias(nxt)
                     sp.wait_ge(scratch_out[1], CH * 16)
```

> Edit, against e12_b_late_spread (373.37 us): on SP, p2's bias rows (bias_bc) are loaded behind the stores of agg_n and ahead of the wait for their landing. In e11_b_late and e12_b_late_spread y of p2 began at 39.99 and 39.77, 3 us sooner than in e5_split_late, yet p2's m product waited 2.63 us: bias_bc, issued at 39.6 behind the landing of agg_n and landed 4.5 later beside b's loads, held VectorE's y_out of p2 for 5.23 us, GpSimd's x_lo came late and lay beside VectorE's mask (2.15 us for an operation of 0.22), and TensorE went on at granted clock 0.50 from 53. Theory (that one load is the whole loss): bias_bc lands by 40.5, y_out of p2 at 41 to 41.5, m of p2 at 49 to 50 with idle 0.9, no slow stretch there, y of p3 60.0 to 61.2 (64.90), y of p4 82.2 to 83.5 (87.16), median 368 to 369.5. Rival (the clock or another load in b's way takes the place): y of p3 still at 63 or later, median over 371.5.

371.99 us, 1.4 under e12 (of another group), but m of p2 at 53.88: the load still ran beside b and landed some 7.5 us after its issue at 38.1. The rival holds.

**e14: e13, with keep_busy(6) ahead of p1's scores.**

> Edit, against e13_bias_first: keep_busy(6), products of ones that nothing reads, ahead of the scores of p1, in the 1.7 us in which TensorE waits for kT. In e5_split_late, e11_b_late and e12_b_late_spread the granted clock is 0.50 from about 29 to 32 us and the first half of p0's convolution takes 3.3 to 3.7 us in place of 2.0. Theory (the idle time of 1.7 us between p1's y and scores is what precedes the fall): clock 1.00 through 24 to 36, that half in 2.0 us, y of p2 1 to 1.4 us sooner than in e13_bias_first, median lower by 0.8 to 1.4. Rival (what went before 24 us, the thin products of the start and p0's part, is what precedes it): the stretch is slow all the same, median the same within 0.5.

372.68 us, no gain in the median. The clock did stay at 1.00 from 20 to 48 us (0.50 at 32 to 34 in e13), so the theory holds for the fall of the clock, and y of p2 stands at 39.49, of which 1.6 us against e13 are an earlier y of p1. (The first half took 2.66 us, with a wait of 0.3 for a piece of the regroup in it.) But all of b now ran beside SP's next transfers: `bias_bc` landed 8.9 us after its issue at 35.5, SP could pass agg_n's landing only at 42.8, and p1's regroup, issued behind it from 47.2, held TensorE for 2.36 us ahead of p1's convolution, which then took 3.78 at granted clock 0.50.

**e15: e14, with half of b behind toep's load and half behind p1's m copies.**

> Edit, against e14_fill_best (372.68 us): the first two of the four loads of b go right behind toep's (13.7 us), the last two stay behind p1's m copies (33 us). In e14_fill_best the clock stayed at 1.00 from 24 to 36 and y of p2 began at 39.49, but p2's bias rows, issued at 35.5 beside all of b (2 MB, 33 to 42 us), landed 8.7 us later and agg_n's stores as late, so m of p2 came at 54.02. Theory (bytes in flight ahead of the small transfer: 1 MB is 2.5 us, 2 MB 5 us): first half is in by 19, ahead of p1's weights issued at 20, so y of p1 is still at 24; second half by 37 to 38, so bias_bc has landed by 39.5 to 40.5 and agg_n by 39, m of p2 at 49 to 50, y of p3 at 59.5 to 60.7 (66.00), y of p4 82 to 83, median 367 to 368.5. Rival (half of b is enough to hold either p1's weights or the bias rows past the date at which they are needed): y of p1 after 25 or m of p2 after 51.5, median 370 to 372.5.

Its profiled execution, 367.58 us, is the shortest of any here, with `bias_bc` landing in 4.8 us: y of p2 40.42, m of p2 50.27, y of p3 61.30 (forecast of the changed kernel: 63.1), y of p4 83.70. The last three are 0.3 to 0.7 us after the expected dates. But y of p1 waited 2.08 us and stood at 26.49 in place of 24, which is the rival's sign that half of b is enough to hold p1's weights, and the median, 372.14, lies in the rival's range: only two of six executions are under 371. What sets the others back was not profiled.

## Why the prediction missed

The forecast of 369.3 us was too low by 5.3, and its range ended just below the result. The steps, in its order:

- *Start.* `pair_w` landed at 12.1, not 11.0; the product took 0.69 and the two reductions 1.39 together, as taken. y of p0 14.37 against 13.2. (`pack_m` is 324 KB in the unit of the rows, not 332, worth under 0.1 us.)
- *p0's attention.* m product 21.92 (21.55 forecast), x1 28.24 (27.6): right within 0.7 us. The fast level was there from 18 on (20 forecast).
- *Path of TensorE.* **The step that failed: "the last of SP's is issued at 29.6 and lands at 32.5 with the loads of b beside it."** The 2.9 us came from the median of the kernel before, 2.6, so b beside it was put at 0.3. In the trace the transfers took 6.4 (SP) and 7.2 us (ScalarE) in the median, and b, forecast to be in within 5 to 6 us of 23.7, landed only at 35.4. I had a row for a regroup in company, 5.3 us beside one load of x [rows 3], and did not use it in the sum for p0's. e1, with b's loads away, has p3's y at 63.60 and takes 2.9 of the 5.3 us off the median. That leaves 2.4 us (371.70 against 369.25) which this step does not explain.
- *The clock.* "I take the fast level from 20 on" failed too: 0.50 from 32 to 38, 1.3 us by the medians of e2. Rival 2 named it and the stretch; its argument against (no single gap above 1.5 us) failed, for the gap ahead of p1's scores was 1.71, less than the 2.52 that kept the speed before. It is a slip of its own: the clock was down before the wait for the regroup began.
- *m of p1* came at 38.57, not 33.5. SP's chain, forecast to end last, did not: y of p2 followed z_first(1) without a wait. The slack that the forecast gave TensorE ahead of it took up 1.8 of these 5.1 us, so *y of p2* was late by 3.3 and *p3's y* by 3.5 (66.62 against 63.1; 20.8 us from y to y, 20.6 forecast).
- *Given back.* 2.1 us up to p4's y and 1.0 more up to p5's, 3.1 in all against 2.5. The out wait was 1.73 (1.9 to 2.0 forecast). GpSimd was not first there (rival 1 did not happen), but it was at 60.46, ahead of the two a_low, which took 4.22 in place of 2.4; the conv wait came one pair later than said.

Sum: 3.5 for b's shadow and the clock, 0.6 more given back, and the rest, under 0.3, unexplained: the 4.35 us between 7.5 forecast and 3.15 in the profiled execution. The medians differ by another 1.1 (2.06 between them), which no run explains.

Of the forecast's signs of being wrong, two were seen: granted clock 0.50 after 20 us, and p4's y later than 90 (90.09). Two rivals had the pieces. Rival 5 had this very mechanism, a regroup at 5.3 us beside b and TensorE idle over 3 with the clock falling; it set it aside because b would be in by then, and it expected y of p2 to wait for x of p2, which did not happen. Rival 4 had slips of 2 us and 4.4 given back; 10.0 less 2 less 4.4 is 3.6, or 3.1 with the 0.5 for p2's convolution, not the "under 1.9" that it states, and its 0.07 of chance was too little.

A rule bears on the failed step: the Trainium skill, "DMA: Bandwidth & Descriptors", section "Issuing engines are not separate DMA queues", states that transfers of SP and ScalarE end on the same 16 DMA engines and interleave. The trace agrees: the same 64.5 KB, 3.1 us alone and 6.4 beside the other queue's 2 MB.

## What to carry to other kernels

A load is not free because its data are needed late (b was issued at 23.5 and first read at 59.8): list the small transfers that come due while its bytes are in flight, and price each by a row of the same size that had company. Moving the large load only chose its victim here (regroup, weights, bias rows, in turn). Splitting it gave the shortest single execution (e15), but no better median than e1, which only moved it. A wait on small transfers and a fall of the clock can stand side by side with different causes; the dates of both tell them apart. And a start that is made earlier also moves GpSimd's passes, which may land on VectorE's smallest operations.

## What was not expected of the hardware

- Transfers of 64 and 128 KB took 2 to 3 times as long to land beside 2 MB of another queue: regroup 6.4 us against 3.1; bias rows 8.9, against 4.8 with 1 MB beside them and 2.9 in the median of before.
- VectorE's tensor_scalar on 32x8 elements took 2.16 us beside one GpSimd pass, 0.22 without; a tensor_tensor on 64x64 took 1.98 (e6) in place of 0.22.
- The length of one gap does not tell whether TensorE's clock falls. In e9 it stayed at 1.00 through idle times of 2.88 and 1.26 us; in the changed kernel, e5, e11, e12 and e13 it fell behind gaps of 1.71 and 0.22, and six filler products in the first of these gaps (e14) kept it at 1.00. What decides it is not shown.
- With these loads moved about, executions of one kernel spread by up to 5.5 us (e15) where e1's spread by 1.6.
